# Five unread bf16 products behind the projection of the heads in a step-pipelined vision tower

### What is the reference?

```python
h = tok(x)                    # x (8, 64, 64, 64): 8 images x 4096 tokens x 64 channels; silu, sigmoid features, projection
h = h + attn(layernorm(h))    # decayed linear attention, 8 heads of 8, chunks of 128, a state carried along the tokens
h = h + ffn(layernorm(h))     # 8 experts 64 -> 256 -> 64 with gelu, the best two of each token, weighted by softmax
```

### What was edited?

Behind each step's projection of the heads, and ahead of the count, TensorE does five more products of 512 bf16 columns by a 128x128 bf16 weight of ones. They write score bank 3 over, nobody reads them, and they wait for nothing and signal nothing. Their second operand is a new buffer that GpSimd fills with ones once.

```diff
+        filler = sb("filler", [P, 512], BF16)
...
+        FILLERS = 5
...
             gp.memset(ones_bf[:], 1.0)
+            gp.memset(filler[:], 1.0)
...
                 last.then_inc(proj_ready, 1)
+
+
+                for n in range(FILLERS):
+                    te.matmul(score_ps[:, 3, :], ones_bf[:, :], filler[:, :], start=True, stop=True)
```

### What did one profiled run look like?

The page is one execution under the profiler, slowest core; times in us unless marked ns, Lnnn a source line. Parts: engine busy times, 40 slices in busy tenths (PEclk is TensorE's granted clock), DMA queues, the critical chain, the costliest instruction groups (busy, mean ns, idle before and its releaser), DMA issues.

```text
span 2020.8 us, 65829 instructions
## 1 busy us (share of the span) xinstructions
PE 1689.2 (84%) x25564; PEld 1235.2 (61%) x25564; DVE 800.5 (40%) x3321; ACT 710.9 (35%) x1655; POOL 845.7 (42%) x1222
## 2 busy tenths in 40 slices
PE   5999989898988988898988988997188888888886
PEld 3777767677766767677776766776044444444443
DVE  2544434443434344343334434444233343433433
ACT  3322223222323223222222223221055555555554
POOL 1233324332333333233233324333246666666666
PEclk9865566565557567555557657656599999999999
DMA  2111111111111111111111111111344333333331
GB/s 55 37 34 36 30 34 34 32 29 32 35 32 35 29 38 35 30 35 29 31 32 35 31 29 42 29 24 24 104 118 117 110 107 114 101 108 111 115 102 37
DMA packets 99971, 109.83 MB, mean 54 GB/s; under 512 B 21952, under 2 KB 71783, under 8 KB 99728
## 3 DMA queue, kind: packets, MB, share of 16 engines
q1 hardware_dynamic: 79760, 88.42, 16.1%
q0 software_dynamic: 19968, 17.66, 3.5%
HBM read 67.45 MB, written 25.39 MB: 46 GB/s over the span
## 4 chain that ended last, share of the span: by engine, by line
PE 82%; issue 5%; DVE 5%; ACT 4%; SPq 2%; POOL 0%; DMA 0%; ACTq 0%; DVEq 0%; POOLq 0%
PE score_ps L1232 9%; PE qkv_ps L1244 9%; PE score_ps L1066 8%; PE qkv_ps L1106 8%; PE front_ps L1123 6%; PE score_ps L1165 6%; PE score_ps L1033 4%; PE qkv_ps L1099 4%; PE qkv_ps L1042 3%; PE score_ps L1156 3%; ACT y_T L715 3%; PE front_ps L1254 3%; PE qkv_ps L1113 3%; PE front_ps L1023 3%; PE qkv_ps L1046 3%
## 5 line engine op out<-in xcount | busy, mean ns | idle before, releaser
L572 POOL DMA_INDIRECT out<-result,rows x368 | 363.1, 987 | 219.2 <-issue 137.0
L523 POOL TENSOR_TENSOR rstd<-var,minus_half 128x4 f32<-128x4 f32 x64 | 66.6, 1041 | 598.4 <-DVE var L779 598.4
L543 POOL DMA_INDIRECT scratch<-sent,dest x256 | 259.1, 1012 | 76.0 <-issue 76.0
L706 ACT ACTIVATE hidden<-score_ps,weights 128x512 f32<-128x512 f32 x368 | 223.1, 688 | 169.4 <-PE score_ps L1232 169.4
L808 DVE TENSOR_TENSOR probs<-score_ps,decay_mask 128x512 f32<-128x512 f32 x256 | 159.0, 684 | 168.6 <-PE score_ps L1066 168.6
L1232 PE MATMUL score_ps<-x_T,weights 64*128 64x256 f32 x1472 | 185.4, 391 | 2.0 <-ACT x_T L699 1.7
L973 DVE TENSOR_TENSOR weighted<-front_ps,rows 128x512 f32<-128x512 f32 x92 | 63.6, 692 | 309.7 <-PE front_ps L1254 309.7
L1106 PEld LDWEIGHTS qkv_ps<-v_pad,k_dec 64*128 64x128 f32 x1024 | 155.6, 295 | 41.6 <-issue 41.6
L830 DVE SCALAR_TENSOR_TENSOR sent<-score_ps,rstd,h 128x64 f32<-128x64 f32 x256 | 55.0, 278 | 317.7 <-PE score_ps L1173 317.7
L1066 PE MATMUL score_ps<-qk_heads 8*64 8x64 f32 x8192 | 169.2, 305 | 11.8 <-DVE gate_sb L839 4.2
L1244 PE MATMUL qkv_ps<-hidden,weights 128*64 128x512 f32 x736 | 178.2, 605 | 0.0
(11 more groups left out here) (158 smaller groups left out, 2864.9 us busy)
## 6 DMA issues: line engine op xcount, KB each, us to landing
weights<-in_bucket_weights SPq DMA_DIRECT2D x92, 388.0 KB, 3.4
xin<-in_x SPq DMA_DIRECT2D x128, 128.0 KB, 2.8
qk_heads<-qk_T SPq DMA_DIRECT2D x256, 64.0 KB
rows<-scratch SPq DMA_DIRECT2D x92, 140.0 KB, 2.1
out<-result,rows POOLq DMA_INDIRECT x368
scratch<-sent,dest POOLq DMA_INDIRECT x256
scratch<-padding_sb SPq DMA_DIRECT2D x29, 140.0 KB, 2.0
padding_sb<-in_padding SPq DMA_DIRECT2D x1, 140.0 KB, 2.2
```

Source lines behind the costliest of these rows:

```text
L543: gp.indirect_dma_start(out=scratch[:, :], out_offset=bass.IndirectOffsetOnAxis(ap=dest[two(y)][:, b:b + 1], axis=0), in_=sent[y.slot][:, ...
L572: gp.indirect_dma_start(out=out.rearrange("b t c -> (b t) c"), out_offset=bass.IndirectOffsetOnAxis(ap=ids, axis=0), in_=result[two(k)][:, ...
L706: sc.activation(hidden[two(k)][n][:, :].rearrange("p (q i t) -> p i q t", q=2, i=2), up_ps[:, 2 * (n // 2):2 * (n // 2) + 2, 2 * P * (n % ...
```

### What were the times without the change?

| | |
|---|---|
| time, median of 3 (lowest to highest) | 2029.14 us (2009.82 to 2037.71) |
| profiled execution, its span | 2022.64 us, 2020.8 us |
| TensorE (PE) busy, share of the span | 1689.2 us, 84% |
| VectorE, ScalarE, GpSimd busy | 800.5, 710.9, 845.7 us |
| chain that ended last | PE 82%, issue 5%, DVE 5%, ACT 4% |
| granted TensorE clock, 200 to 1400 us (first stage) | 0.62 of full speed |
| granted TensorE clock, 1450 to 2000 us (second stage) | 0.98 |
| waits of PE from 200 to 1400 us: count L1142 for VectorE | 83.2 us in all, 55 times |
| waits of PE from 200 to 1400 us: moments L1033, "issue" | 44.2 us in all, 11 times |

### Did it help?

New time over old: 0.939, so faster.

The kernel with the five products took 1900.14 us (median of 4, 1886.21 to 1911.77), against 2023.39 us for the kernel before in the same comparison (median of 4). The ratio is 0.939, with a 95% interval of 0.929 to 0.948: 123 us less. The profiled execution took 1900.51 us, its span 1898.7 us against 2020.8 us.

A forecast was written before the change was run, and what follows sets the result against it. The prediction took TensorE, at a granted clock of 0.62, to bound the first stage; 2029 us less 145 us (2.3 us a step), with the second stage unchanged, gave 1884 us, stated as 1885 us, range 1825 to 1960 us.

The forecast's parts named there:

- TensorE and its clock bound the first stage, and steps differ by clock: First stage: TensorE is nearly the whole chain at clock 0.62; steps took 16.7 us mostly at full clock, 26.8 mostly at half.
- The products fit into the count's wait at full clock, 1.2 us against 1.5 us: TensorE's wait for VectorE at the count: five products take 1.2 us at full clock, 2.4 us at half, 0.9 us beyond it.
- The empty wait is what lets the clock fall: Count's wait for VectorE, 83.2 us in 55: the clock fell to 0.51 behind it, and rose to 0.96 behind long, wide products.
- Not all of the lost clock comes back: First-stage steps: of at most 3.7 us a step, 60% was taken, 2.3 us, as small score products still lower the clock.
- The share of 60% of the possible 3.7 us: First stage: 17.5 us a step at full clock against 21.2, at most 237 us in 64; 145 us of it taken.
- The issue gaps keep cooling the engine: First stage: an issue gap of 4 us in one step of four still cools TensorE; gaps total 44.2 us in 55 steps.
- The products as pure cost, 2070 us, if small products alone pulled the clock down: First stage: products don't hold the clock; about 45 half-clock steps pay 0.9 us each; chance 0.04 of slower by over 2%.

### Why was the prediction right?

**The main cause.** The time fell from 2023.4 to 1900.1 us because TensorE's granted clock in the first stage rose from 0.62 to 0.73 between 200 and 1300 us (level 0.5 is 1.2 GHz, level 1.0 is 2.4 GHz). The five products keep the array at dense work for 1.2 us in which it had waited for VectorE. The clock, won at the end of a step, then outlasts the beginning of the next. From 200 to 1200 us, 30 of the clock's 47 falls came within 2.1 us of a step's start before the change, and none after it, when 36 of 49 came 4.8 to 7.0 us into a step. Two runs show that the clock is the cause. With the same five products cut to 16 columns the kernel took 2012.8 us at a clock of 0.64. With all 512 columns but 8 of 128 rows, it took 2014.6 us at a clock of 0.62, though the wait was just as full of work. (The kernel before took 2033.0 us beside these two.) The clock over whole executions says the same beyond the one that was profiled: 0.714 to 0.741 in 19 executions of the kernel before, 0.722 to 0.750 in ten with 8 rows, 0.729 to 0.761 in ten with 16 columns, and 0.806 to 0.819 in four with the change.

The Trainium skill, "TensorE: Matmul & The Clock Gate", Part 1, says that the throttled clock is the default state and that activity releases it. The trace agrees (a clock of 0.62 without the products, 0.73 with them), and the run on 8 rows adds that activity is not the same as busy time: products that took the same time gave a ratio to the kernel before of 0.996 on 8 rows and of 0.939 on 128.

**Point by point.**

- *TensorE and its clock bound the first stage, and steps differ by clock.* Right. Steps were 21.2 us apart and are 19.3 us apart; 1.94 us times 63 is the 122 us by which the span shrank. At an equal clock the steps are no shorter: 18.7 us at 0.73 before, 19.0 us after; 16.7 us at 0.90 before, 16.8 to 17.0 us after. The gain is that more steps run at the higher clock.
- *The products fit into the count's wait at full clock, 1.2 us against 1.5 us.* Right. Five took 1.24 us at full clock (read where all five are on record, in the run with ten products) and the wait shrank from 1.52 to 0.46 us. At half clock five took 2.34 us (read in the run with the products in another place), as against 2.4 us forecast. That price is seldom paid in the wait, since the end of a step mostly runs at full clock: the median of one product was 379 ns, which is the figure at full clock, against 634 ns at half.
- *The empty wait is what lets the clock fall.* Half right. At the start of the step it came out: before, the clock fell a little over 1 us into the step read, and with the products it held for about 5 us. But filling the wait is not enough, as the run on 8 rows shows, and an empty wait does not forbid a higher clock. With the products moved out of it, to a place ahead of the scores, and the wait empty at 1.51 us, the clock rose to 0.71 all the same. In these runs the clock went with the number of full products in a step, not with the wait: 0.62 to 0.64 with none, 0.71 and 0.73 with five, 0.89 with ten. The wait is where they cost least: in the other place the kernel took 1973.5 us (ratio 0.972, against 0.939 in the wait).
- *Not all of the lost clock comes back.* Right in kind. The gain was sized at 2.3 us a step and 145 us in all, and was 1.9 us and 123 us, since the clock still falls 5 to 7 us into a step, around its small products of gate, turning and scores, on few columns or 8 rows. With five more products ahead of the scores the clock went to 0.89 and the time to 1837.1 us. The share of 60% of the possible 3.7 us was taken by judgement, and measured 52% (1.94 / 3.7); that the forecast of 1885 us came within 15 us of the measured time is in part luck. Its sum was also a little off: 60% of 3.7 us is 2.2 us a step and 142 us in all, not 2.3 and 145. And 3.7 us was no upper bound, for the 16.7 us behind it is a step at a clock of 0.90; with the products in the other place, steps at 1.00 took 15.0 to 16.3 us.
- *The issue gaps keep cooling the engine.* Right in kind, but they cost less than before. They stayed (43.8 us in 11 steps), and a step behind one still began at half clock. In the gap before 607.23 us the clock fell only at 606.1 us, having stood at 1.00 from 604 to 606 us while TensorE did nothing. The step behind it took 19.4 us where such a step had taken 22.6 us, since its later part now recovers.
- *The products as pure cost, 2070 us, if small products alone pulled the clock down.* It didn't come about with full products. The run on 8 rows came nearest to it: in its profiled execution, the slowest of ten, steps took 21.34 us against 20.78 us, but over all the time was within noise of the kernel before (ratio 0.996, 0.991 to 1.002).

### What carries over to other kernels?

Where TensorE bounds a stage and its granted clock there is below 1.00, compare steps of the same work at different clocks before anything else: the distance between them (16.7 against 22.7 us here) is the prize. A wait of TensorE for another engine was here a nearly free place for dense bf16 products that nobody reads. Products of 512 columns on all 128 rows did it (ratio 0.939); with 8 rows the gain was gone (0.996), and with 16 columns all but gone (0.989). Put in a place with little wait, they still raised the clock, but each step paid for them (0.972); on top of the five in the wait that was worth paying (0.912).

### What did the runs show of the hardware beyond that?

- The clock answered to how much of the array worked: 1.25 us of products on 8 rows in each step left it at 0.62, and 1.24 us of the same on 128 rows raised it to 0.73.
- The granted clock read 1.00 from 604 to 606 us in the changed kernel with TensorE idle all that time, and then 0.53 from 606 to 608 us. It fell at 606.1 us, 1.1 us before the idle stretch ended, so that most of the price is paid by the work behind it.
- Close to full clock (0.89, with ten products a step), a new stop of TensorE came up, 67.7 us in 43 times inside the 128 small head products, with no releaser in the profile. In the changed kernel those products show no such row among the waits. Each stop ended 1.1 to 1.6 us after a 16 KB transfer landed on the DMA queue for instructions, and the stops recur at four fixed places of the loop. That suggests a wait for instructions, but no run tests it, and the cause stays open.
- One kernel's executions spread by 0.8 to 2.9% (1999.46 to 2049.74 us before in 19; 1974.93 to 2025.77 us with 16 columns in 10; 1886.21 to 1911.77 us with the change in 4; 1946.51 to 2002.74 us with the products in the other place in 4; 1829.88 to 1844.80 us with ten products in 4). The time goes with the clock over the execution: of the 19 before, the fastest had 0.741 and the slowest 0.714. Step lengths come in a few values (mostly near 16.7, 18.7, 21.2 and 22.7 us in the profiled execution before).
